# Two stacked products instead of three per head in the exact spread of keys and queries, and an earlier release of the first down-projection

**Trace summary.** The page is one execution under the profiler, slowest core; times in us unless marked ns, Lnnn a source line. Parts: engine busy times, 40 slices in busy tenths (PEclk is TensorE's granted clock), DMA queues, the critical chain, the costliest instruction groups (busy, mean ns, idle before and its releaser), DMA issues.

```text
span 146.6 us, 4594 instructions; the slowest of 8 cores (145.4 to 146.6 us)
## 1 busy us (share of the span) xinstructions
PE 123.8 (84%) x1623; PEld 82.5 (56%) x1623; DVE 82.8 (56%) x214; ACT 85.3 (58%) x180; POOL 47.0 (32%) x79
## 2 busy tenths in 40 slices
PE   5996688888676499999998999998977799999980
PEld 5573554647524467365553344433345599999970
DVE  1668878692377862647684677772144643333363
ACT  4066699781453661753688777789417905444450
POOL 7250767476992028296222211311001000000000
PEclk9999999999568557999999999999999999999998
DMA  3870999142000002004167910000000000000001
GB/s 110 198 175 10 258 223 259 16 64 49 5 0 4 4 2 65 0 6 125 36 166 238 338 76 0 4 0 0 4 0 2 0 0 7 0 0 0 0 4 38
DMA packets 8848, 9.13 MB, mean 62 GB/s; under 512 B 4762, under 2 KB 7450, under 8 KB 8314
## 3 DMA queue, kind: packets, MB, share of 16 engines
q1 hardware_dynamic: 8682, 8.77, 22.7%
q10 hardware_dynamic: 144, 0.06, 0.2%
HBM read 7.85 MB, written 0.98 MB: 60 GB/s over the span
## 4 chain that ended last, share of the span: by engine, by line
PE 60%; ACT 16%; DVE 12%; issue 9%; DVEq 1%; ACTq 0%
PE ps L998 9%; PE ps L981 7%; PE ps L827 6%; PE ps L812 5%; PE ps L785 5%; PE ps L550 5%; PE ps L587 3%; PE ps L871 2%; ACT probs L1223 2%; ACT ex L1114 2%; PE ps L733 2%; PE ps L849 2%; PE ps L685 2%; PE ps L700 1%; ACT M L1060 1%
## 5 line engine op out<-in xcount | busy, mean ns | idle before, releaser
L1530 DVE TENSOR_REDUCE neg_max<-ps 128x2 f32<-128x1024 f32 x16 | 19.3, 1223 | 7.1 <-PE ps L785 7.1
L1223 ACT ACTIVATE probs<-ps 128x512 f32<-128x512 f32 x32 | 18.4, 596 | 3.8 <-PE ps L812 3.0
L1251 ACT ACTIVATE Z<-ps,late_sb 128x256 f32<-128x256 f32 x32 | 13.3, 471 | 12.5 <-PE ps L981 12.3
L998 PE MATMUL ps<-w_sb,Z 128*128 128x128 f32 x128 | 15.5, 276 | 1.1 <-ACT Z L1251 1.1
L998 PEld LDWEIGHTS ps<-w_sb,Z 128*128 128x128 f32 x128 | 15.3, 192 | 1.7 <-issue 1.4
L981 PE MATMUL ps<-M,w_sb 128*128 128x256 f32 x64 | 15.0, 381 | 0.0
L1619 DVE SCALAR_TENSOR_TENSOR sq<-ps,weight,sq 128x128 f32<-128x128 f32 x16 | 5.6, 351 | 15.1 <-PE ps L998 15.1
L550 PE MATMUL ps<-idle 128*128 128x512 bf16 x41 | 13.8, 472 | 0.0
L812 PE MATMUL ps<-Qs,states 128*128 128x256 bf16 x64 | 11.8, 274 | 0.9 <-ACT Qs L1211 0.3
L981 PEld LDWEIGHTS ps<-M,w_sb 128*128 128x128 f32 x64 | 11.6, 190 | 1.3
L827 PE MATMUL ps<-probs,Qblk 128*32 128x256 f32 x128 | 10.0, 389 | 0.0
(11 more groups left out here) (222 smaller groups left out, 244.6 us busy)
## 6 DMA issues: line engine op xcount, KB each, us to landing
w_sb<-w SPq DMA_DIRECT2D x4, 1024.0 KB, 10.9
states<-k_scratch SPq DMA_DIRECT2D x2, 288.0 KB
b_sb<-b SPq DMA_DIRECT2D x1, 512.0 KB, 4.8
k_scratch<-U SPq DMA_DIRECT2D x3, 128.0 KB
late_sb<-late SPq DMA_DIRECT2D x1, 347.0 KB, 6.5
Qs<-q_scratch SPq DMA_DIRECT2D x2, 144.0 KB
xT_sb<-xT SPq DMA_DIRECT2D x1, 256.0 KB, 3.0
x<-x_rows SPq DMA_DIRECT2D x1, 256.0 KB, 3.8
```

The costliest lines, as they stand in the source:

```text
L998: mm = nc.tensor.matmul(ps[:, down_banks(x)[q], 0:P], hidden[:, x % 2, f, q * P:(q + 1) * P], w2[:, x, f, :], start=f == 0, stop=f == FF_B ...
L1223: nc.scalar.activation(probs[:, g % 2, k, j:j + 2, :].rearrange("p j t -> p (j t)"), ps[:, TILE_BANKS[k % 2], :], ACT.Exp).then_inc(s_prob ...
L1251: nc.scalar.activation(hidden[:, x % 2, f, :], ps[:, bank, c:c + OWN], ACT.Gelu_apprx_tanh, bias=late[:, n:n + 1]).then_inc(s_gelu, 1)
L1530: nc.vector.tensor_reduce(neg_max[:, p % 2, j * NQ:(j + 1) * NQ], ps[:, 2 * (u % 2):2 * (u % 2) + 2, :], AX, ALU.max, negate=True).then_in ...
```

**Timings so far.**

| | before |
|---|---|
| median of 3 runs | 149.95 us (148.42 to 587.86) |
| the profiled execution, its own time | 148.17 us |
| its span, slowest of 8 cores | 146.6 us (cores 145.4 to 146.6) |
| TensorE matmul busy | 123.8 us, 84% |
| ScalarE busy | 85.3 us, 58% |
| VectorE busy | 82.8 us, 56% |
| GpSimd busy | 47.0 us, 32% |
| chain that ended last, by engine | PE 60%, ACT 16%, DVE 12%, issue 9% |
| TensorE clock granted, mean of the profiled core | 0.938 |

**Task.**

```python
def attention(x, w_qkv, b_qkv, w_o, b_o):
    ...
    scores = jnp.einsum('bqhd,bkhd->bhqk', q, k) / jnp.sqrt(jnp.float32(dh)).astype(x.dtype)
    probs = jax.nn.softmax(scores, axis=-1)
    ctx = jnp.einsum('bhqk,bkhd->bqhd', probs, v).reshape(B, T, D)
    return ctx @ w_o + b_o

def moe_ff(x, w_gate, w1, b1, w2, b2):
    t = x.reshape(B * T, D)
    probs = jax.nn.softmax(t @ w_gate, axis=-1)
    tw, ti = lax.top_k(probs, TOP_K)
    tw = tw / jnp.sum(tw, axis=-1, keepdims=True)
    out = jnp.zeros_like(t)
    for e in range(N_EXPERTS):
        we = jnp.sum(jnp.where(ti == e, tw, 0.0), axis=-1)
        h = jax.nn.gelu(t @ w1[e] + b1[e]) @ w2[e] + b2[e]
        out = out + we[:, None] * h
    return out.reshape(B, T, D)

h = x + attention(layer_norm(x, ln1_w, ln1_b), w_qkv, b_qkv, w_o, b_o)
return h + moe_ff(layer_norm(h, ln2_w, ln2_b), w_gate, w1, b1, w2, b2)
```

**Change tried.** The high and the middle part of each operand are stacked on 128 rows: rows 0 to 63 hold the high part of the channels of the first two groups, rows 64 to 127 the middle part of the same channels. One product spreads both, and a second one, on the low part in rows 64 to 127, completes the head. For this the projection weights hold the first 64 columns twice. The last two groups, which go through DRAM, get a projection of their own (keys in rows 0 to 63, queries in rows 64 to 127), which ScalarE copies out and GpSimd splits into three parts. What GpSimd did at that place before (the base of the residual) moves behind its third split of the maxima. The filling products ahead of the spreads go from six to two. `down(0)` waits for the semaphore of one of the products on the way to the routing weight instead of the weight itself.

```diff
-            for g in range(SPREAD):
-                r = slice(MD * HPU * g, MD * HPU * (g + 1))
-                sp.dma_start(row_of[r, g, :], a["row_of"]).then_inc(d_spread, 16)
...
-            store_k(0, s_hi_k)
-            store_q(0, s_hi_q)
-            store_k(1, s_mid_k)
-            store_q(1, s_mid_q)
-            store_q(2, s_lo_q)
-            store_k(2, s_lo_k)
+            for half, g in product(range(STACKED), range(SPREAD)):
+                at = HALF * half + MD * HPU * g
+                sp.dma_start(row_of[at:at + MD * HPU, g, :], a["row_of"][half]).then_inc(d_spread, 16)
+
+            for n in range(PARTS):
+                sp.wait_ge(s_parts_kq, n + 1)
+                sp.dma_start(k_scratch[SPREAD:, n].rearrange("g d j t -> g (d j) t"), parts_kq[0:HALF, n, :]).then_inc(s_k_stored, 16)
+                sp.dma_start(q_scratch[SPREAD:, :, n].rearrange("g d j t -> (g d) j t"),
+                             parts_kq[HALF:P, n, 0:OWN]).then_inc(s_q_stored, 16)
...
             nc.gpsimd.memset(v_b[:, :, :, MD:MD + 1], 1.0).then_inc(s_clear, 1)
 
-            pool.wait_ge(s_rstd1, 1)
-            for q in range(NQ):
-                ins = nc.gpsimd.tensor_scalar(x1[:, q, :], y0[:, q, :], moments[:, q, 0:1], rstd[:, q:q + 1], ALU.subtract,
-                                              ALU.mult)
-            then(ins)
-            nc.gpsimd.tensor_tensor(h[:], x1[:], l("bias_o").unsqueeze(1).to_broadcast([P, NQ, E]),
-                                    ALU.add).then_inc(s_hbase, 1)
+            pool.wait_ge(s_kq, 1)
+            nc.gpsimd.tensor_tensor(parts_kq[:, 0, :], rows_kq[:], ones[:].to_broadcast([P, S]), ALU.mult).then_inc(s_parts_kq, 1)
+            pool.wait_ge(s_parts_kq, 1)
+            then(nc.gpsimd.tensor_tensor(rest_kq[:], rows_kq[:], parts_kq[:, 0, :], ALU.subtract))
+            nc.gpsimd.tensor_tensor(parts_kq[:, 1, :], rest_kq[:], ones[:].to_broadcast([P, S]), ALU.mult).then_inc(s_parts_kq, 1)
+            pool.wait_ge(s_parts_kq, 2)
+            nc.gpsimd.tensor_tensor(parts_kq[:, 2, :], rest_kq[:], parts_kq[:, 1, :], ALU.subtract).then_inc(s_parts_kq, 1)
+
+            def base():
...
             for p in range(PAIRS):
                 split_max(p)
+                if p == 2:
+                    base()
...
             nc.tensor.matmul(ps[:, 7, 0:OWN], w_qkv2[:, 0:E], xnT[:, 0:OWN], start=True, stop=True).then_inc(s_q_ps, 1)
+            nc.tensor.matmul(ps[:, KQ_BANK, :], w_qkv2[:, 3 * E:], xnT[:], start=True, stop=True).then_inc(s_k_ps, 1)
...
+            def spread(out, g, kind, j, n, stack, low):
+
+                if n == HIGH:
+                    return nc.tensor.matmul(out, row_of_b[:, g, kind, j, HIGH, :], stack, start=True, stop=False)
+                return nc.tensor.matmul(out, row_of_b[:, g, kind, j, LOW, :], low, start=False, stop=True)
...
-                for n in range(PARTS):
-                    mm = nc.tensor.matmul(ps[0:K_ROWS, bank, :], row_of_b[:, 1, 0, j, n, :], parts_k[:, n, :],
-                                          start=n == 0, stop=n == PARTS - 1)
+                for n in (HIGH, LOW):
+                    mm = spread(ps[0:K_ROWS, bank, :], 1, 0, j, n, stack_k[:], low_k[:])
...
-            warm(WARM[8], 1)
+            warm(WARM[8], 2)
             pe.wait_ge(s_clear, 1)
-            pe.wait_ge(s_identb, 1)
-            pe.wait_ge(d_spread, SPREAD * 16)
-
-            ALL = range(PARTS)
-            spread_queries(0, (0,))
-            spread_keys(0, (0, 1))
-            spread_queries(0, (1, 2))
-            spread_queries(1, ALL)
-            spread_keys(0, (2,))
+            pe.wait_ge(d_spread, STACKED * SPREAD * 16)
+
+            ALL = (HIGH, LOW)
+            spread_queries(0, ALL)
+            spread_queries(1, (HIGH,))
+            spread_keys(0, (HIGH,))
+            spread_queries(1, (LOW,))
+            spread_keys(0, (LOW,))
             spread_keys(1, ALL)
...
                 if x == 0:
-                    pe.wait_ge(s_weight, 1)
+                    pe.wait_ge(s_tilt, 1)
...
             act.wait_ge(s_rest_k, 1)
-            nc.scalar.activation(parts_k[:, 1, :], rest_k[:], ACT.Copy).then_inc(s_mid_k, 1)
+            nc.scalar.activation(stack_k[HALF:P], rest_k[HALF:P], ACT.Copy).then_inc(s_mid_k, 1)
+            act.wait_ge(s_k_ps, 2)
+            nc.scalar.activation(rows_kq[:], ps[:, KQ_BANK, :], ACT.Identity, bias=l("bias_kq2")).then_inc(s_kq, 1)
...
             dve.wait_ge(s_gexp, 1)
-            then(nc.vector.tensor_tensor(left[:], left[:], wide(best[:]), ALU.mult))
+            nc.vector.tensor_tensor(left[:], left[:], wide(best[:]), ALU.mult).then_inc(s_tilt, 1)
+            dve.wait_ge(s_tilt, 1)
             then(nc.vector.tensor_tensor(left[:], left[:], hot[:], ALU.add))
             nc.vector.tensor_scalar(weight[:], left[:], 0.5, None, ALU.mult).then_inc(s_weight, 1)
```

More of the change, by code:

```diff
@@ L52 @@
 PARTS = 3
+STACKED = 2
 K_ROWS = PARTS * PARTS * MD
@@ L172, in two_layers @@
         Vblk = sb("Vblk", [P, NT, ROWS_Y, QD, COLS_X])
-        (row_of,) = within(Vblk, (SPREAD, HPU * PARTS * K_ROWS))
-        (row_of_b,) = within(Vblk, (SPREAD, 2, HPU, PARTS, K_ROWS), dt=BF16)
+        (row_of,) = within(Vblk, (SPREAD, HPU * STACKED * K_ROWS))
+        (row_of_b,) = within(Vblk, (SPREAD, 2, HPU, STACKED, K_ROWS), dt=BF16)
         Qblk = sb("Qblk", [P, QH, NT, P])
@@ L189, in two_layers @@
         bias_q2 = sb("bias_q2", [P, 1])
-        parts_q, parts_k = within(U3, (PARTS, OWN), (PARTS, S), dt=BF16)
+        stack_q, low_q, stack_k, low_k, parts_kq = within(U3, (OWN,), (OWN,), (S,), (S,), (PARTS, S), dt=BF16)
+        rows_kq, rest_kq = within(ex, (S,), (S,))
         Qs = sb("Qs", [P, UNITS, HPU, OWN], BF16)
@@ L231, in two_layers @@
         s_y0, s_stats, s_var1, s_rstd1, s_rstd2, s_xn, s_ln = sems("s_y0 s_stats s_var1 s_rstd1 s_rstd2 s_xn s_ln")
[L232 to L235, removed]
+        (s_xnT_ps, s_xnT, s_const2, s_k_ps, s_q_ps, s_v2_ps, s_hi_k, s_hi_q, s_mid_k, s_lo_k, s_mid_q, s_lo_q,
+         s_k_stored, s_q_stored, s_clear, s_v2) = sems(
+            """s_xnT_ps s_xnT s_const2 s_k_ps s_q_ps s_v2_ps s_hi_k s_hi_q s_mid_k s_lo_k s_mid_q s_lo_q
+            s_k_stored s_q_stored s_clear s_v2""")
         s_load = {g: sem(f"s_load_{g}") for g in range(SPREAD, UNITS)}
-        s_keys_ps, s_keys, s_queries_ps, s_queries, s_queries_late, s_rest_k = sems(
-            "s_keys_ps s_keys s_queries_ps s_queries s_queries_late s_rest_k")
+        s_keys_ps, s_keys, s_queries_ps, s_queries, s_queries_late, s_rest_k, s_kq, s_parts_kq = sems(
+            "s_keys_ps s_keys s_queries_ps s_queries s_queries_late s_rest_k s_kq s_parts_kq")
         s_keys1_ps, s_keys1, s_queries1_ps, s_queries1 = sems("s_keys1_ps s_keys1 s_queries1_ps s_queries1")
@@ L319, in down_banks @@
             return DOWN_BANKS[x % 2]
-        TILE_BANKS, MAX_BANK, CTX_BANK = (4, 5), 7, 6
+        TILE_BANKS, MAX_BANK, CTX_BANK, KQ_BANK = (4, 5), 7, 6, 1
         CTXT_BANKS, H_BANKS, HT_BANKS, IDLE_BANK = (0, 2), (1, 3), (7, 5), 4
         FETCH_PAD = 72
-        WARM = (5, 0, 6, 0, 3, 2, 7, 0, 6, 7, 2, 2, 1, 2)
+        WARM = (5, 0, 6, 0, 3, 2, 7, 0, 2, 7, 2, 2, 1, 2)
         def turns_of(g):
@@ L506, in _ @@
             pool.wait_ge(d_weights, 6 * 16)
-            nc.gpsimd.tensor_scalar(w_qkv2[:, 0:E], w_qkv2[:, 0:E], MD ** -0.5, None, ALU.mult).then_inc(s_q_scaled, 1)
-            nc.gpsimd.tensor_scalar(bias_q2[:], l("bias_q2"), MD ** -0.5, None, ALU.mult).then_inc(s_q_scaled, 1)
-            nc.gpsimd.tensor_scalar(ident_b[:], ident[:], 1.0, None, ALU.mult).then_inc(s_identb, 1)
+            nc.gpsimd.tensor_scalar(w_qkv2[:, 0:E], w_qkv2[:, 0:E], MD ** -0.5, None, ALU.mult).then_inc(s_const2, 1)
+            nc.gpsimd.tensor_scalar(bias_q2[:], l("bias_q2"), MD ** -0.5, None, ALU.mult).then_inc(s_const2, 1)
+            nc.gpsimd.tensor_scalar(w_qkv2[:, 4 * E - HALF:], w_qkv2[:, 4 * E - HALF:], MD ** -0.5, None, ALU.mult).then_inc(s_const2, 1)
+            pool.wait_ge(s_const2, 3)
+            nc.gpsimd.tensor_scalar(l("bias_kq2")[HALF:P], l("bias_kq2")[HALF:P], MD ** -0.5, None, ALU.mult).then_inc(s_const2, 1)
+            pool.wait_ge(s_const2, 4)
+            nc.gpsimd.tensor_scalar(ident_b[:], ident[:], 1.0, None, ALU.mult).then_inc(s_const2, 1)
             pool.wait_ge(s_sgn, 2 * len(AV_PIECES))
@@ L518, in _ @@
             nc.gpsimd.memset(v_b[:, :, :, MD:MD + 1], 1.0).then_inc(s_clear, 1)
-            pool.wait_ge(s_rstd1, 1)
-            for q in range(NQ):
-                ins = nc.gpsimd.tensor_scalar(x1[:, q, :], y0[:, q, :], moments[:, q, 0:1], rstd[:, q:q + 1], ALU.subtract,
-                                              ALU.mult)
-            then(ins)
-            nc.gpsimd.tensor_tensor(h[:], x1[:], l("bias_o").unsqueeze(1).to_broadcast([P, NQ, E]),
-                                    ALU.add).then_inc(s_hbase, 1)
+            pool.wait_ge(s_kq, 1)
[6 more added lines that the diff above has]
+            def base():
```

(67 more changed lines are left out.)

29 lines of the change are left out of this document (11 added, 18 removed).

**Effect.** New time over old: 0.9941, so faster.

The changed kernel takes 148.5 us (median of 24 runs) where the kernel before takes 149.07 us in the same comparison: a ratio of 0.9941, with a 95% interval of 0.9917 to 0.9965. Measured again beside the kernel before, on another occasion, the ratio was 0.9979 (0.9955 to 1.0003). So the change is worth some 0.3 to 0.9 us (the second interval reaches just past 1), and the likeliest time of the prediction, 147.0 us, was not reached. In some executions of either kernel the cores of one die run longer at a lower granted clock; ratios and means over runs here are taken from the others.

The account below looks back on a forecast made before the run. Between 66 and 80 us TensorE was taken to bound the kernel, with VectorE's maxima and ScalarE's copies close behind. 0.9 + 0.55, about 1.4 us off 148.4 us, gave 147.0 us, range 145.4 to 149.0 us.

Parts of the forecast that it names:

- The first down-projection starts 0.55 us earlier: Expert stage: first down-projection starts near 116.8 us instead of 117.38 us, 0.55 us earlier, with TensorE full from there on.
- Each spread loses a third: Spread products on TensorE: 0.43 us off six key products, 0.22 us off six query products, about 0.25 us per later triple.
- The stage as a whole gains 0.9 us: Stage between 66 and 80 us: TensorE sheds some 2.3 us, of which 0.9 us was counted as gain.
- The first of these terms: Up to TensorE's turn of the first maxima, at 73.1 us before: a gain capped at about 0.5 us.
- The second term: After 77 us, two key spreads that alternate with copies: 0.4 us more gain.
- The maxima cap what TensorE's saving can bring: First two maxima take 2.38 us of VectorE, GpSimd's split ends at 72.8 us: gain there capped at about 0.5 us.
- The strongest way to slower: GpSimd's four operations delay the first split some 0.5 us and loads about 3 us: near 150.5 us; no separate chance given.
- The other half of that rival: GpSimd's four operations end near 72 us and push the first split of the maxima past its place by some 0.5 us.
- Within 2% of the time before: Whole kernel: time within 2% of before, chance 0.83; faster by over 2% 0.13, slower by over 2% 0.04.

**Why the prediction was wrong in its size.**

The direction was right, the size was not: 1.4 us or about 1% was forecast, and 0.6% and 0.2% were measured in two comparisons. The main cause of the measured outcome is the one line that lets the first down-projection start before the routing weight: that line alone, in the kernel before, gave a ratio of 0.9962 (0.9950 to 0.9975), and the changed kernel without it gave 1.0016 (0.9990 to 1.0041). The new spread alone brings no time that can be measured, though it takes a third of the products out. Times below are medians of eight cores, counted between the starts of instructions.

- **The first down-projection starts 0.55 us earlier, and all of it reaches the end.** Right. The stretch from the gate's products to it fell from 5.42 to 4.85 us, 0.57 us, with a constant expert stage of 24.61 us behind it. With this line alone in the kernel before, the time fell from 148.03 to 147.47 us.
- **Each spread loses a third, 0.22 to 0.25 us for the products of one key spread.** Right, a little less: 0.65 us became 0.45 us. With a third product put back into every spread of the changed kernel, the stretches up to score 7 (the scores of the eighth head) grew by 1.08 us and the span of the median core by 0.86 us.
- **The stage as a whole gains 0.9 us: 0.5 us up to the point where TensorE turns the first maxima, 0.4 us behind it.** The first of these terms is the step that failed. From the key projection to that turn (TensorE transposes the maxima that GpSimd has split) the kernel took 11.26 us before and 11.36 us after, so in place of the gain of 0.5 us there is a loss of 0.1 us. The forecast took the end of GpSimd's split as a point in time that stays where it is, with TensorE's saving filling the room up to it. But the maxima can't start before the first scores, and the way from the key projection to the first scores got 0.32 us longer, 6.59 to 6.91 us; the end of the split moved back with them, from 10.90 to 11.22 us, and TensorE's saving became 0.46 us of idle time ahead of it. The forecast priced the extra projection against four filling products and put this way at nothing. The 0.32 us has two parts. 0.22 us is there when ScalarE starts its first copy of spread keys (5.74 us before, 5.96 us after): the first stacked product needs the middle part, and VectorE makes it in the tile that holds the high part, behind a wait on its own result. With the high part in a tile of its own, the copy started at 5.76 us and the first scores at 6.76 us; VectorE's wait itself is 0.09 us of that. The other 0.10 us is read from the rows of TensorE's sequencer, which has one semaphore wait more ahead of the first scores; no run took that one out. The second term was well sized: from the turn of the first maxima to score 7 the time fell from 7.85 to 7.28 us, 0.57 us.
- **The maxima cap what TensorE's saving can bring.** Right as a mechanism: TensorE now idles 0.46 us until GpSimd's split of the first maxima is there. What the cap left was not 0.5 us but nothing.
- **The strongest way to slower was GpSimd's new split, through late maxima and late loads of the last two groups.** It did not come to 150.5 us, but a small form of it is there. The four operations took 1.43, 1.15, 1.04 and 1.16 us and not 1.4 us each. The first load is issued 14.3 us after the key projection instead of 9.8 us, 4.5 us later and not 3, and the third group's first scores waited for a load for 1.0 and 1.3 us on one core each in two of the profiles of kernels with the two-product spread. Each time it was the slowest core, and each time the other cores had issued the load at about the same time and did not wait over 0.2 us. Over the runs of kernels with this spread, the slowest core stands 0.94 us above the median core, and 0.65 us in kernels with three products a spread. That this difference of 0.3 us is all late loads is likely and not shown: with one of GpSimd's four operations left and the middle and low parts left out, which should have brought the loads 3 us sooner, they came only 0.4 us sooner (0.6 us on the median of eight cores). The other half of that rival, that GpSimd's split pushes the maxima back, is refuted: with one of its four operations left, score 0 to score 7 took 11.72 us as against 11.73 us.
- **Within 2% of the time before was the likeliest outcome, at 0.83.** Right, but the absolute time was too low. It was counted down from the lowest of three runs before, 148.4 us, while the median of the kernel before is 149.07 us in the full comparison. The range, 145.4 to 149.0 us, held the time all the same.

What stays open: the stretches of the median core add up to 1.0 us less than before (0.32, 0.06 and 0.33 us more, 0.79, 0.31 and 0.57 us less), the median core's spans to 0.69 us, and the slowest core's to 0.35 us. The last step is the greater distance of the slowest core from the median. The 0.3 us between the first two compares one profile with the mean of eleven runs and was not followed further.

**What to carry to other kernels.**

Cutting work on the busiest engine pays only from the moment its inputs are ready: when parts are stacked into one product, the product waits for the last part, so look at what makes the parts, and at every wait ahead of the first product, before counting the products. A cap that hangs on the start of the stage moves with it. When a stage gets faster, check the transfers that it meets on all cores and not only on the profiled one, because the slowest core is the time; compare how far it lies above the median core. And a wait for a result that the product behind it does not read can be moved to an earlier step: here that one line brought 0.57 us, and the whole rebuilt spread alone brought nothing that could be measured.

**What was not expected of the hardware.**

VectorE stands still for 0.3 us at one place in the kernel before and at another in the kernel after. In the kernel before, between the statistics and their aggregation behind the output projection, VectorE idled 0.46 us on core 0:

```profile
109.36 0.18 DVE L1570 BATCH_NORM_AGGREGATE moments<-stats 128x2 f32<-128x6 f32 x1 [0.46 <-DVE stats L1569]
```

In the kernel after, the same gap is 0.15 us, and there is a new one at the end, which the profile puts down to nothing ("issue"):

```profile
107.49 0.18 DVE L1586 BATCH_NORM_AGGREGATE moments<-stats 128x2 f32<-128x6 f32 x1 [0.15 <-DVE stats L1585]
...
141.87 0.35 DVE L1636 SCALAR_TENSOR_TENSOR sq<-ps,weight,sq 128x128 f32<-128x128 f32 x1 [0.38 <-issue]
```

That is the 3.92 to 3.61 us of one stretch and the 4.66 to 4.99 us of another. It was the same on all eight cores and in every kernel with the new spread, and absent where only the wait was changed. The two almost cancel. That the gap belongs to a place in VectorE's program and not to an operation, and that it is the fetching of instructions, are guesses that no run here tests.

The loads' distance from the stores was the other surprise. The last key store and the first load that waits for the key stores, first in the kernel before, then in the kernel after:

```profile
68.30 0.53 SPq L396 DMA_DIRECT2D k_scratch<-U  x1
71.67 0.85 SPq L413 DMA_DIRECT2D states<-k_scratch  x1
```

```profile
70.42 0.52 SPq L397 DMA_DIRECT2D k_scratch<-U  x1
...
74.71 0.86 SPq L405 DMA_DIRECT2D states<-k_scratch  x1
```

It is 3.4 us before, with key stores of 128 KB, and 4.3 us after, with stores of 64 KB and a query store issued behind the last of them; in the kernel that stores the high part three times, with the six stores close together, it was 4.4 to 5.1 us by core. So half the size did not make it shorter. What sets it, no run here shows.
